# Key projection of one group by seven half-size products

## The diff under test

For the second sequence's second group (`by_products`) the keys too are made by the seven products: weights are quadrants of H or their sums S1 to S4, inputs are the quadrants of the group and the sums T1 to T4. This makes 28 units of 12 matmuls in place of 16 of 24. The sums of H are made in eight slices during the first sequence's second group: SyncE's queue loads quarters of `h_s`, GpSimd adds, ScalarE and VectorE split, and the slice is stored to `hs_s`. The input sums of the second sequence's second group now have to be there before its keys, so its chunks 10 to 15 are prepared earlier, and the sums of the first group too. Product banks of all seven-product stages are now 4 to 7 and 0 to 3 (before: 2 to 5, and 0, 1, 6, 7). VectorE's low part of an added result follows one unit later.

```diff
     wvs_d = ext("wv_s", [7, 4, 128, E], BF16, "Internal")
...
+    hw = [t.rearrange("p (o a c) -> p o a c", o=4, a=2) for t in (ln, xin[0].bitcast(BF16))]
+    hs = [t.rearrange("p (o c) -> p o c", o=4)
+          for t in (xin[1], tf.rearrange("p q c -> p (q c)")[:, 0:1024])]
...
             ("S4", "B22", 1, False, "add", "C12")]
     T_NAMES = ["T1", "T2", "T3", "T4"]
+    S_NAMES = ["S1", "S2", "S3", "S4"]
+    def b_cols(G, name, a, j):
+        b = slice(j * 128, j * 128 + 128)
+        if name in ("B11", "B21"):
+            return v[:, 8 * G:8 * G + 4, ("B11", "B21").index(name), a, b]
+        if name in ("T2", "T3"):
+            return v[:, 8 * G + 4:8 * G + 8, ("T2", "T3").index(name), a, b]
+        return ko[:, :, ("B12", "B22", "T1", "T4").index(name), a, b]
+    def k_out(G, name, r):
+        t = kg[:, r + 4 * int(name[1] == "2"), 2 * G + int(name[2] == "2")]
+        return t, t.rearrange("p a c -> p (a c)").bitcast(F32)
+    def by_products(s, G):
+        return s > 0 and G == 1
...
-    STAT_AT = [{0: 6, 1: 7, 9: 8, 12: 9}, {8: 8, 12: 9}]
-    HIGH_AT = [{0: 6, 2: 7, 10: 8, 13: 9}, {9: 8, 13: 9}]
+    STAT_AT = [{0: 6, 1: 7, 9: 8, 12: 9}, {7: 8, 9: 9, 11: 10, 13: 11}]
+    HIGH_AT = [{0: 6, 2: 7, 10: 8, 13: 9}, {8: 8, 10: 9, 12: 10, 14: 11}]
...
-    CHUNK_UNDER = {k: 10 + k for k in range(6)}
...
+    CHUNK_UNDER = [{k: 10 + k for k in range(6)}, {k: 12 + k for k in range(4)}]
+    SUMS_AT = [[{8: [0, 1, 2], 9: [3], 10: [4], 11: [5, 6], 12: [7], 13: [8, 9], 14: [10], 15: [11]},
+                {4: [0, 1], 5: [2], 6: [3, 4], 7: [5], 8: [6, 7], 9: [8], 10: [9, 10], 11: [11],
+                 12: [12, 13], 13: [14], 14: [15]}],
+               [{0: [0], 1: [1, 2], 2: [3], 3: [4, 5], 4: [6], 5: [7, 8], 6: [9], 7: [10],
+                 8: [11, 12], 9: [13], 10: [14, 15]}, {}]]
     SUMS_UNDER = {(0, 0): 12, (0, 1): 13, (0, 3): 14, (1, 0): 15}
-    def sums_at(G, w):
-        return [w] if G else SUMS_AT.get(w, [])
+    SUMS_V = {(2, 2): 0, (2, 3): 1, (3, 0): 2, (3, 2): 3, (3, 3): 4, (4, 1): 5, (4, 2): 6, (5, 0): 7,
+              (5, 1): 8, (5, 3): 9, (6, 0): 10, (6, 2): 11, (6, 3): 12}
+    SUMS_K = {(0, 1): 13, (0, 2): 14, (0, 3): 15}
+    HW_KG = {14: 0, 15: 1}
+    HW_V = {(0, 1): 2, (1, 0): 3, (1, 3): 4, (2, 2): 5, (3, 1): 6, (4, 0): 7}
+    def sums_at(s, G, w):
+        return SUMS_AT[G][min(s, 1)].get(w, [])
...
+                if by_products(s, G):
+                    for k in range(7):
+                        for r in range(4):
+                            yield ("K", s, G, k, r), 0
...
-        elif key[0] == "V":
-            b = ((2, 3, 4, 5), (0, 1, 6, 7))[PROD[key[3]][2]][key[4]]
+        elif key[0] in ("V", "K"):
+            b = ((4, 5, 6, 7), (0, 1, 2, 3))[PROD[key[3]][2]][key[4]]
...
+            if by_products(s, G):
+                for k in range(7):
+                    for r in range(2):
+                        item["K", s, G, k, r] = len(items)
+                        items.append(("K", s, G, k, r))
...
+    N_HW = 8
+    def load_item(eng, n):
+        kind, _, _, k, r = items[n]
+        out = ring[n % 4].rearrange("p (j c) -> p j c", j=2)
+        if kind == "KG":
+            out, src = ring[n % 4], h_d[r]
+        elif kind == "V":
+            src = wvs_d[W_OPS.index(PROD[k][0]), 2 * r:2 * r + 2].rearrange("j p c -> p j c")
+        elif PROD[k][0] in S_NAMES:
+            eng.wait_ge(hw_out, 16 * N_HW)
+            src = hss_d[S_NAMES.index(PROD[k][0]), 2 * r:2 * r + 2].rearrange("j p c -> p j c")
         else:
-            wait_full(eng, "KG", s, G, 1 if G else a, b)
-    def load_item(eng, n):
-        if items[n][0] == "KG":
-            out, src = ring[n % 4], h_d[items[n][4]]
-        else:
-            _, _, _, k, r = items[n]
-            out = ring[n % 4].rearrange("p (j c) -> p j c", j=2)
-            src = wvs_d[W_OPS.index(PROD[k][0]), 2 * r:2 * r + 2].rearrange("j p c -> p j c")
+            i, f = int(PROD[k][0][1]) - 1, int(PROD[k][0][2]) - 1
+            src = h_d[4 * i + 2 * r:4 * i + 2 * r + 2, :, f * E:f * E + E].rearrange(
+                "j p c -> p j c")
         eng.dma_start(out=out, in_=src).then_inc(ring_in[n % 4], 16)
...
+        def weight_load(n):
+            r, q = n // 2, n % 2
+            if n == 0:
+                wait_lt(SY, 0, NCH - 1)
+            elif n == 1:
+                wait_lo(SY, 0, NCH - 2)
+            else:
+                SY.wait_ge(hw_out, 16 * (n - 1))
+            for i in range(2):
+                ld(hw[n % 2][:, 2 * i:2 * i + 2], h_d[4 * i + r].rearrange(
+                    "p (k a c) -> p k a c", k=2, a=2)[:, :, :, q * 256:q * 256 + 256], hw_in[n % 2])
...
-            for k in CHUNK_UNDER:
-                prepare(s, CHUNK_UNDER[k])
+            for m in CHUNK_UNDER[min(s, 1)].values():
+                prepare(s, m)
             spill(s, NCH - 1)
+            if s == 0 and NSEQ > 1:
+                weight_load(0)
+                weight_load(1)
+                for n in range(N_HW):
+                    SY.wait_ge(v_hl, n + 1)
+                    r, q = n // 2, n % 2
+                    ld(hss_d[:, r, :, q * 512:q * 512 + 512].rearrange("o p c -> p o c"),
+                       hw[n % 2].rearrange("p o a c -> p o (a c)"), hw_out)
+                    if n + 2 < N_HW:
+                        weight_load(n + 2)
+                SY.wait_ge(hw_out, 16 * N_HW)
...
+        def weight_sums(n):
+            if n == 0:
+                wait_lo(GP, 0, NCH - 1)
+            if n == 1:
+                GP.wait_ge(v_tl, sums_before(0, 1) + 16)
+            if n >= 2:
+                GP.wait_ge(v_hl, n - 1)
+            GP.wait_ge(hw_in[n % 2], 32 * (n // 2 + 1))
+            a11, a12, a21, a22 = [hw[n % 2][:, i] for i in range(4)]
+            s1, s2, s3, s4 = [hs[n % 2][:, i] for i in range(4)]
+            both = hs[n % 2][:, 2:4]
+            then(GP.tensor_tensor(both, a21, a22, ALU.add))
+            then(GP.tensor_tensor(s1, s3, s4, ALU.add))
+            GP.tensor_tensor(s2, s1, a11[:, 0], ALU.subtract)
+            then(GP.tensor_tensor(both, a11, a21, ALU.subtract))
+            GP.tensor_tensor(s2, s2, a11[:, 1], ALU.subtract)
+            then(GP.tensor_tensor(s3, s3, s4, ALU.add))
+            then(GP.tensor_tensor(s4, a12[:, 0], s2, ALU.subtract))
+            GP.tensor_tensor(s4, s4, a12[:, 1], ALU.add).then_inc(g_hs, 1)
...
+            if s == 0 and NSEQ > 1:
+                for n in range(N_HW):
+                    weight_sums(n)
+                GP.wait_ge(v_hl, N_HW)
...
+        def key_product(s, g, k):
+            _, b, _, starts, _, _ = PROD[k]
+            for r in range(4):
+                key = ("K", s, g, k, r)
+                ps = PS[bank[key]]
+                if r == 0 and b in T_NAMES:
+                    T.wait_ge(v_tl, sums_before(s, g) + 12 + T_NAMES.index(b) + 1)
+                if r == 0 and k == 0:
+                    for c in range(4):
+                        wait_lt(T, s, 8 + 2 * c)
+                if r % 2 == 0:
+                    wait_item(T, item["K", s, g, k, r // 2])
+                wait_empty(T, *key)
+                wt = ring[item["K", s, g, k, r // 2] % 4][:, r % 2 * E:r % 2 * E + E]
+                if PROD[k][0] in S_NAMES:
+                    wt = wt.rearrange("p (q a f c) -> p a q f c", q=2, a=2, f=2)
+                    blocks = [[wt[:, a, j // 2, j % 2] for j in range(4)] for a in range(2)]
+                else:
+                    wt = wt.rearrange("p (a f c) -> p a f c", a=2, f=4)
+                    blocks = [[wt[:, a, j] for j in range(4)] for a in range(2)]
+                for j in range(4):
+                    hi, lo = blocks[0][j], blocks[1][j]
+                    T.matmul(ps, hi, b_cols(g, b, 0, j), start=(starts and j == 0), stop=False,
+                             skip_group_check=not starts)
+                    T.matmul(ps, hi, b_cols(g, b, 1, j), start=False, stop=False,
+                             skip_group_check=not starts)
+                    t = T.matmul(ps, lo, b_cols(g, b, 0, j), start=False, stop=(j == 3),
+                                 skip_group_check=not starts)
+                t.then_inc(full[bank[key]], 1)
...
-                for h, e in kg_units(g)[N_TAIL if s and not g else 0:]:
-                    keys(s, g, h, e)
+                if by_products(s, g):
+                    for k in range(7):
+                        key_product(s, g, k)
+                else:
...
+            if by_products(s, 1):
+                T.wait_ge(v_vl, 12 * (phases.index(("K", s, 1)) + 1))
+                for k in range(7):
+                    for r in range(4):
...
-                    T.wait_ge(v_vl, 24 * (s + 1))
+                    T.wait_ge(v_vl, 12 * (phases.index(("V", s, 1)) + 1))
...
-                SC.wait_ge(v_cp, s + 1)
+                if s:
+                    wait_full(SC, "AV", s - 1, NCH - 1, 1)
+                else:
+                    SC.wait_ge(v_cp, 1)
```

(180 more changed lines are left out.)

## What the kernel has to compute

```python
x = L0_attn_x                                   # [16, 2048, 1024]
xn = _layernorm(x)
q = einsum('bse,ke->bsk', xn, WQ); k = einsum('bse,ke->bsk', xn, WK)
v = einsum('bse,ve->bsv', xn, WV)
scores = einsum('bsk,btk->bst', q, k) * 1024 ** -0.5
masked = where(tril(scores) == 0, -inf, scores)
x = x + _layernorm(einsum('bst,btv->bsv', softmax(masked), v))
# then simple_rms_norm, 8-bit rounding of the rows, and a dense layer:
x = x + _layernorm(_L0_ffn_ref(_layernorm(x), w_int8, weight_scale, bias))
```

## Where the time went without the edit

| | |
|---|---|
| time, median of 3 runs | 1580.76 us |
| profiled execution: time / span of its slowest core | 1582.73 us / 1581.7 us |
| PE (TensorE matmuls) busy | 1533.3 us, 97% |
| DVE (VectorE), ACT (ScalarE), POOL (GpSimd) busy | 52%, 28%, 22% |
| granted TensorE clock, mean of each core | 0.992 to 0.995 |
| PE's share of the chain that ended last | 79% |

### Its profile

The page is one execution under the profiler, slowest core; times in us unless marked ns, Lnnn a source line. Parts: engine busy times, 40 slices in busy tenths (PEclk is TensorE's granted clock), DMA queues, the critical chain, the costliest instruction groups (busy, mean ns, idle before and its releaser), DMA issues.

```text
span 1581.7 us, 21742 instructions; the slowest of 8 cores (1573.9 to 1581.7 us)
## 1 busy us (share of the span) xinstructions
PE 1533.3 (97%) x7360; PEld 711.7 (45%) x7360; DVE 823.1 (52%) x1602; ACT 436.8 (28%) x814; POOL 347.2 (22%) x285
## 2 busy tenths in 40 slices
PE   7998999999999999999999999999999999999994
PEld 3443444444444444445444444444444454444441
DVE  4636654211434656566776664322325566656566
ACT  4534453222211112122433344212211221122121
POOL 0214820520110101011331850350020101101021
PEclk9999999999999999999999999999999999999997
DMA  8888988113353444435897679412152433445341
GB/s 237 228 218 249 266 226 227 54 45 103 113 123 60 94 108 97 94 89 132 180 228 206 167 181 241 130 54 83 64 172 53 115 82 84 110 96 102 84 106 53
DMA packets 226557, 211.66 MB, mean 134 GB/s; under 512 B 176528, under 2 KB 176528, under 8 KB 226448
## 3 DMA queue, kind: packets, MB, share of 16 engines
q1 hardware_dynamic: 198112, 133.19, 35.7%
q10 hardware_dynamic: 19264, 44.05, 9.0%
q0 software_dynamic: 9072, 33.03, 6.8%
HBM read 122.16 MB, written 45.09 MB: 106 GB/s over the span
## 4 chain that ended last, share of the span: by engine, by line
PE 79%; DVE 8%; DMA 4%; issue 3%; ACT 3%; SPq 1%; POOL 1%; DVEq 0%; ACTq 0%; POOLq 0%
PE ps L861 7%; PE ps L859 7%; PE ps L860 7%; PE ps L840 6%; PE ps L844 6%; PE ps L842 6%; PE ps L894 6%; PE ps L881 5%; PE ps L880 5%; PE ps L882 5%; PE ps L819 5%; PE ps L818 5%; PE ps L820 5%; DMA qt<-qn 2%; SPq L500 1%
## 5 line engine op out<-in xcount | busy, mean ns | idle before, releaser
L859 PE MATMUL ps<-kg,qb 128*128 128x512 bf16 (+3 forms) x640 | 219.2, 347 | 0.0
L860 PE MATMUL ps<-kg,qb 128*128 128x512 bf16 (+3 forms) x640 | 219.2, 347 | 0.0
L861 PE MATMUL ps<-kg,qb 128*128 128x512 bf16 (+3 forms) x640 | 218.9, 347 | 0.0
L765 POOL TENSOR_TENSOR yy<-xc,yy 128x1024 f32<-128x1024 f32 x31 | 72.8, 2348 | 649.0 <-ACT yy L1071 649.0
L880 PE MATMUL ps<-v,pt 128*128 128x512 bf16 x544 | 206.2, 379 | 0.0
L881 PE MATMUL ps<-v,pt 128*128 128x512 bf16 x544 | 206.2, 379 | 0.0
L882 PE MATMUL ps<-v,pt 128*128 128x512 bf16 x544 | 206.2, 379 | 0.0
L894 PE MATMUL ps<-wfb,qt 128*128 128x512 bf16 x512 | 120.2, 389 | 23.8 <-DMA qt<-qn 23.3
L950 ACT ACTIVATE stc<-stc,c 128x1 f32<-128x1 f32 x96 | 28.2, 294 | 392.2 <-DVE stc L1307 207.9
L1218 DVE TENSOR_TENSOR kg<-ps,kg 128x512 bf16<-128x512 f32 x64 | 43.8, 688 | 139.1 <-ACT kg L1000 139.0
L1049 ACT ACTIVATE row<-row,stc 128x1024 f32<-128x1024 f32 (+7 forms) x48 | 43.1, 898 | 243.7 <-DVE stc L1285 243.7
(11 more groups left out here) (181 smaller groups left out, 2738.1 us busy)
## 6 DMA issues: line engine op xcount, KB each, us to landing
ring<-wv_s ACTq DMA_DIRECT2D x56, 512.0 KB, 4.7
qb<-q_s SPq DMA_DIRECT2D x32, 512.0 KB, 4.8
xc<-x POOLq DMA_DIRECT2D x31, 512.0 KB, 5.0
out<-yy POOLq DMA_DIRECT2D x31, 512.0 KB, 5.6
ring<-h_s ACTq DMA_DIRECT2D x28, 512.0 KB, 4.5
xin<-x SPq DMA_DIRECT2D x24, 512.0 KB, 5.5
wv_s<-vso SPq DMA_DIRECT2D x4, 1792.0 KB, 11.2
q_s<-ko SPq DMA_DIRECT2D x12, 512.0 KB, 4.8
```

The costliest lines, as they stand in the source:

```text
L859: T.matmul(ps[:, 0:w], qh, kh, start=(j == 0), stop=False)
L860: T.matmul(ps[:, 0:w], qh, kl, start=False, stop=False)
L861: t = T.matmul(ps[:, 0:w], ql, kh, start=False, stop=(j == EC - 1 and k + 1 < len(ws)))
```

## Expected

TensorE was taken to bound the kernel where the change acts. 1580.8 us less 10.4 for matmuls and 1.5 for banks, plus 2 for added work, gave 1570.9, about 1571 us; range 1567.5 to 1577.

## Timing with the edit

Slower: a run takes 0.84% more time than it did.

The changed kernel is slower: 1597.84 us against 1581.72 us in the runs beside it, and the ratio is 1.0084 with a 95% interval of 1.0066 to 1.0102.

What follows compares the result with a forecast made beforehand.

Steps and rivals of the forecast that it cites:

- The matmuls saved: Key stage of the second sequence's second group: 48 fewer matmuls at 0.216 us, saving 10.4 us.
- The new banks: Value products start in bank 4, unused by key units; a 1.8 us wait for VectorE's key split goes; 1.5 us gained.
- The weight slices: First sequence's value products: about 9 us a slice against 7.8 us between places; ScalarE up to 9 us behind; 1 us charged.
- The input sums moved forward: Second sequence: earlier chunks and input sums meet a DMA share of up to 1.03; 1 us charged.
- The strongest way to be slower: Late weight sums hold ScalarE; ring refills late, 3 us in each of five products, input sums too; about 1599 us.

## Looking back

### Why the prediction was wrong

The main cause: the change put two series of ScalarE steps ahead of the time at which GpSimd could deliver them. ScalarE works in the order of its program, and the steps behind, which free TensorE's banks and refill its weights, came late. Moving the two series to other places, with all the work kept, took the kernel from 1.0084 to 0.9942 of the time before, that is from 13.3 us slower to 9.2 us faster. The prediction had TensorE bound and gave the added work on the other engines 2 us in all, 1 us for the weight sums and 1 us for the earlier chunks and input sums. These two terms failed: the work cost 24.4 us over three stages, in the mean of the eight cores.

- **The matmuls saved: right.** The prediction took 48 matmuls at 0.216 us, 10.4 us. The rebuilt key stage went from 82.9 to 72.5 us in the mean, without a wait. 72.52 us, as on six of the eight cores, for 336 matmuls is 215.8 ns each. The Trainium skill, "TensorE: Matmul & The Clock Gate", section "Wait — 56ns, not 53.3ns?", gives 215.7 ns for 512 columns at the full clock; the trace agrees.
- **The new banks: right.** The prediction counted 1.5 us for a wait of the value products for VectorE's split of the keys, which goes away. In the kernel before, this wait stood ahead of the first sequence's first value products on six of the eight cores, 0.9 to 3.5 us long, 1.7 us in the mean of the eight. No core of the changed kernel has it. In the kernel with the old banks and the early input sums alone, five cores still had it.
- **The weight slices: mechanism right, size wrong, and this term failed first.** The prediction named the right chain (ScalarE held by late slices, then banks and ring) and then charged 1 us. It cost 9.8 us: the first sequence's second value stage took 82.3 us, 72.5 without the weight sums, and 73.0 with the same sums in other places of the order. The prediction let ScalarE's lag grow slowly, with a slice every 9 us against 7.8 us between their places, to at most 9 us, which a slack of 10.4 us was to cover. Two things in this were wrong. First, the round trip: the slices came every 10.0 us in the mean of the eight cores. Three turns of one buffer on the slowest core took 17.7 to 21.7 us: 3.8 to 5.9 for the store, 4.3 to 6.7 for the load, 7.1 to 7.3 for the sums, close to the estimate of 6.5 to 7, and 2.5 for the splits and the next store's issue, which the prediction's cycle left out. Second, and more, the places: the first three slices stood only 5.2 us apart, so ScalarE stood 7.8 to 10.4 us at the third slice on every core, before any slow growth. On the slowest core, where matmuls without a wait would have reached the fifth slice's place at about 357 us, ScalarE began that slice at 374.8, 17 us late. The slack was gone, and TensorE stood 4.4 to 7.2 us for a bank on the eight cores.
- **The input sums moved forward: the step that was missing.** The prediction saw in them only a meeting with a busy DMA, 1 us. The trace before already had what was needed: GpSimd's last output addition of the first sequence ran from 867.88 to 870.22 us, and its first input sum began at 871.37 and ended at 875.32. ScalarE had copied the fifth key unit at 867.6, and there the new order asks for that sum, 7 us too early; in the old order it took the sum at 882.17, when it was long done. In the changed kernel ScalarE waited 7.0 us for it, and the second sequence's first key stage grew by 8.3 us and the value stage behind it, whose ring refills were then late, by 6.3. With the sums alone put back, both fell to 67.5 and 72.8 us and the kernel to 1.0016 of the time before. With nothing but the early sums in the kernel before, it took 1587.6 us against 1579.6; the key stage grew by 6.1 us, but the value stage behind it kept its 72.8 us. What the early sums need beside them to cost the 6.3 us there is open.
- **The clock after a stall: left out.** A timeline of TensorE at the stall in the second sequence's first key stage:

```profile
885.78 0.38 PE L927 MATMUL ps<-kg,ring 128*128 128x512 bf16 x1
890.71 0.58 PE L925 MATMUL ps<-kg,ring 128*128 128x512 bf16 x1 [4.54 <-DVE kg L1402]
891.08 0.63 PE L926 MATMUL ps<-kg,ring 128*128 128x512 bf16 x1
891.51 0.63 PE L927 MATMUL ps<-kg,ring 128*128 128x512 bf16 x1
...
895.22 0.38 PE L927 MATMUL ps<-kg,ring 128*128 128x512 bf16 x1
895.44 0.38 PE L925 MATMUL ps<-kg,ring 128*128 128x512 bf16 x1
```

  The 11 matmuls from 890.71 to 895.22 us take 4.51 us; at 0.216 us they would take 2.37, so the clock adds 2.1 us to a wait of 4.5. But for the first and the last they are 0.43 us apart, that is at 1.2 GHz, and the next ones 0.22 us apart, at 2.4 GHz. The same follows TensorE's 4.16 us wait for ring data, which ended at 937.48. Over the eight cores TensorE's waits in the three stages sum to 17.3 us in the mean; the other 7 of the 24.4 us are then, as an estimate, the low clock behind them. The Trainium skill, the same page, section "HAM oscillation — how this bites in real kernels", has TensorE drop to the half clock over waits for data and start cold behind them. The trace agrees with its 4.16 us wait for ring data; here the 4.54 us wait for a bank does it as well.
- **The strongest way to be slower** named late weight sums, late ring refills and late input sums, and came to 1599 us. It was near in kind, and the range, which ended at 1577 us, left it out. That its number lies within 2 us of the median, 1597.8, is in part luck: it was built from 30 us of loss where 24.4 came, and its late input sums were those of the second sequence's second group, while the late ones were those of the first group; the second group's key products never waited.

### What to carry to other kernels

Work moved into the gaps of a second engine has to be placed where its input is ready, not where that engine has time: in an in-order stream a step that comes too early holds everything behind it, bank releases and refills above all. For each moved step read from the trace when its producer will have finished, and compare the spacing of a series with the full round trip of its buffers (store, load, compute, split), not with the busy share of any engine. Check the first turn by itself: with two buffers the third step needs the first buffer back, and no step may stand closer to the one two before it than a whole turn. Then put the lag that is left at the end of the series against the slack.

### What was not expected of the hardware

- The weight slices are loaded in two issues of 256 KB with 512-byte runs. Each such issue took 4.7 or 5.1 us to landing (medians of the two buffers), as long as the ring's loads of twice the size, 4.0 and 5.5 us in the same profile. From the first issue to GpSimd's first addition it was 4.3 to 6.7 us in three turns of one buffer.
- A wait of TensorE of 4.5 us cost 6.6 us, as the half clock behind it took 2.1 more.
- The two faults taken away singly, the early input sums and then the close weight slices, gave 10.8 us (1.0084 to 1.0016) and 8.9 us (1.0084 to 1.0028), and both together 22.5 us (to 0.9942). In the mean span of the eight cores it was 12.9, 11.9 and 23.3 us, so there the two nearly add. The time is that of the slowest of eight cores, and the cores are hit unequally: in the changed kernel the first sequence's second value stage took from 80.0 to 86.4 us.
